# First attention of a four-layer tower: unselected keys masked by GpSimd instead of by TensorE, the value product two tiles late

## The diff under test

The mask is no longer added to the column scores, except in the block of the first 128 queries and keys. ScalarE writes the transposed mask as 32-bit integers, 1 for a selected key and 0 for another (`Relu` of mask plus 1), and GpSimd multiplies the bit patterns of the exponentials by them (`hide_unchosen`), in place. The value product runs two tiles after its exponentials (`LAG`), with three buffers `pt` in place of two. The counts and the mask tiles are formed over `(q + 1) * 128` columns instead of 512, and the term `fold` is no longer added to the row scores of tile 0.

```diff
 
         nc.gpsimd.affine_select(out=c.tri[:, :], in_=c.tri[:, :], compare_op=ALU.is_ge, fill=0.0,
                                 base=0, pattern=[[1, P]], channel_multiplier=-1)
-        for t in range(TPB):
-            cols = slice(t * T, (t + 1) * T)
-
-            nc.gpsimd.affine_select(out=c.future[:, cols], in_=c.future[:, cols], compare_op=ALU.is_ge,
-                                    fill=1024.0, base=t * P, pattern=[[-1, T]], channel_multiplier=1)
+        nc.gpsimd.affine_select(out=c.future[:, :], in_=c.future[:, :], compare_op=ALU.is_ge,
+                                fill=1024.0, base=0, pattern=[[-1, P]], channel_multiplier=1)
 
         nc.gpsimd.affine_select(out=c.before[:, :], in_=c.before[:, :], compare_op=ALU.is_gt, fill=0.0, base=0,
                                 pattern=[[1, P]], channel_multiplier=-1).then_inc(s["c_made"], 1)
...
     G4 = TPB * C
     sparse, causal = mask == "sparse", mask == "causal"
     tri = sparse or causal
+    LAG = 2 if sparse else 1
+    KEPT = sum(T - i * P for i in range(TPB))
     row, col = attention_slots(sparse, tri, B, LEAD, SHIFT_AT)
     fronted = more is not None and more.spread is not None
     scratch = nc.dram_tensor(f"{name}_scratch", [B, 2, 3, D, H, T], BF16, kind="Internal").ap()
...
             "zero", "sel", "pool", "ks", "st", "ex", "sc", "mx", "nmd", "rp", "vs", "ov", "of", "msk", "g"]
     bufs = [("xfb", CT * T, F32), ("rb", 4 * T, F32), ("hib", 4 * T, BF16), ("midb", 4 * T, BF16),
             ("lob", 4 * T, BF16), ("v", 2 * G4, F32), ("att", 2 * G4, F32), ("afb", 4 * C, F32),
-            ("qs", NG * GH * T, BF16), ("ks_", NG * GH * T, BF16), ("pt", 2 * GH * T, F32), ("selb", GH, BF16),
+            ("qs", NG * GH * T, BF16), ("ks_", NG * GH * T, BF16), ("pt", (LAG + 1) * GH * T, F32), ("selb", GH, BF16),
             ("nmf", 2 * TPB * GH, F32), ("mtb", 2 * TPB * 32, BF16), ("mrow", 2 * T, BF16),
             ("vsb", 2 * TPB * GH * 32, F32), ("osb", T, F32), ("rden", TPB * GH, F32)]
     if pre != "pe" and front is None:
...
     if then is not None:
         bufs += [("hstt", NT * 6, F32), ("top", NT, F32), ("bottom", NT, F32), ("most", 1, F32), ("warm", 1, F32)]
     if sparse:
-        bufs += [("maskb", 2 * TPB * T, BF16), ("maskt", 2 * TPB * T, BF16), ("ksr", T, F32), ("kcol", TPB, F32),
+        bufs += [("maskb", 2 * TPB * T, BF16), ("maskt", 2 * KEPT, I32), ("maska", 2 * P, BF16), ("ksr", T, F32), ("kcol", TPB, F32),
                  ("junk", P, F32), ("eq", P, F32), ("gb", TPB * T, BF16)]
     with stage(k, name, sems, bufs) as s:
         G = GH * T
...
         wb = s["wb"] if front is None else front["wb"]
         qs = [s["qs"][:, i * G:(i + 1) * G] for i in range(NG)]
         ks = [s["ks_"][:, i * G:(i + 1) * G] for i in range(NG)]
-        pt = [s["pt"][:, i * G:(i + 1) * G] for i in range(2)]
+        pt = [s["pt"][:, i * G:(i + 1) * G] for i in range(LAG + 1)]
         nm = [s["nmf"][:, i * TPB * GH:(i + 1) * TPB * GH] for i in range(2)]
         mt = [s["mtb"][:, i * TPB * 32:(i + 1) * TPB * 32] for i in range(2)]
         mrow = [s["mrow"][:, i * T:(i + 1) * T] for i in range(2)]
...
         res = h if out_mode == "h" else x
         if sparse:
             maskb = [s["maskb"][:, i * TPB * T:(i + 1) * TPB * T] for i in range(2)]
-            maskt = [s["maskt"][:, i * TPB * T:(i + 1) * TPB * T] for i in range(2)]
+            maskt = [s["maskt"][:, i * KEPT:(i + 1) * KEPT] for i in range(2)]
+            maska = [s["maska"][:, i * P:(i + 1) * P] for i in range(2)]
 
         def normed(b):
             if front is not None and (b == 0 or pre != "pe"):
...
 
         def max_width(t):
             return (t + 1) * P if tri else T
+
+        def kept(bp, kt, q0):
+            end = sum(T - i * P for i in range(kt + 1))
+            return maskt[bp][:, end - (T - q0):end]
+
+        def weights_of(n, kt):
+            return pt[(TPB * n + kt) % (LAG + 1)]
+
+        def hidden(n, kt):
+            parts = sum(GH // per_bank(i) for i in range(TPB))
+            return parts * n + sum(GH // per_bank(i) for i in range(kt + 1))
 
         class Step:
             def __init__(self, n):
...
 
                 bank = row_slot(row["cnt", b, q])
                 pe.wait_ge(s["g"], TPB * b + q + 1)
+                W = (q + 1) * P
                 for j in range(q + 1):
-                    nc.tensor.matmul(s.ps[:, bank, :], c.tri[:, :] if j == q else c.onesb[:, :],
-                                     s["gb"][:, j * T:(j + 1) * T], start=j == 0, stop=False)
-                nc.tensor.matmul(s.ps[:, bank, :], c.identb[:, :], c.future[:, q * T:(q + 1) * T],
+                    nc.tensor.matmul(s.ps[:, bank, 0:W], c.tri[:, :] if j == q else c.onesb[:, :],
+                                     s["gb"][:, j * T:j * T + W], start=j == 0, stop=False)
+                nc.tensor.matmul(s.ps[:, bank, q * P:W], c.identb[:, :], c.future[:, :],
                                  start=False, stop=True).then_inc(s["sc"], 1)
 
             def mask_transposes(b, kt):
...
                 u = row["max", x.n, t, j // per_slot]
                 bank = row_slot(u) if j % per_slot == 0 else row_bank(u)
                 o = j % per_slot * W
-                fold = sparse and t == 0
                 mm = nc.tensor.matmul(s.ps[:, bank, o:o + W], qs[x.g][0:R, j * T + t * P:j * T + (t + 1) * P],
-                                      ks[x.g][0:R, j * T:j * T + W], start=True, stop=not causal and not fold)
+                                      ks[x.g][0:R, j * T:j * T + W], start=True, stop=not causal)
                 if causal:
                     mm = nc.tensor.matmul(s.ps[:, bank, o + t * P:o + W], c.identb[:, :], c.causal[:, :], start=False,
                                           stop=True)
-                if fold:
-                    mm = nc.tensor.matmul(s.ps[:, bank, o:o + P], c.fold[:, :], c.lnm[:, 0:P], start=False, stop=True)
                 if (j + 1) % per_slot == 0:
                     mm.then_inc(s["sc"], 1)
 
...
                 bank = col_slot(u) if j % per_bank(kt) == 0 else col_bank(u)
                 o = j % per_bank(kt) * W
                 mm = nc.tensor.matmul(s.ps[:, bank, o:o + W], ks[x.g][:, j * T + kt * P:j * T + (kt + 1) * P],
-                                      qs[x.g][:, j * T + q0:(j + 1) * T], start=True, stop=not sparse)
-                if sparse:
-                    mm = nc.tensor.matmul(s.ps[:, bank, o:o + W], c.identb[:, :],
-                                          maskt[x.bp][:, kt * T + q0:(kt + 1) * T], start=False, stop=kt > 0)
-                    if kt == 0:
-                        mm = nc.tensor.matmul(s.ps[:, bank, 0:P], c.fold[:, :], c.lnm[:, 0:P], start=False, stop=True)
+                                      qs[x.g][:, j * T + q0:(j + 1) * T], start=True, stop=not sparse or kt > 0)
+                if sparse and kt == 0:
+                    nc.tensor.matmul(s.ps[:, bank, 0:P], c.identb[:, :], maska[x.bp], start=False, stop=False)
+                    mm = nc.tensor.matmul(s.ps[:, bank, 0:P], c.fold[:, :], c.lnm[:, 0:P], start=False, stop=True)
                 if (j + 1) % per_bank(kt) == 0:
                     mm.then_inc(s["st"], 1)
 
...
                 if causal:
                     pe.wait_ge(s["msk"], 2 * (TPB * x.n + kt + 1))
                 pe.wait_ge(s["ex"], exp_slot(x.n, kt, GH - 1) + 1)
+                if sparse:
+                    pe.wait_ge(s["msk"], hidden(x.n, kt))
                 for j in range(GH):
                     mm = nc.tensor.matmul(s.ps[32 * j:32 * j + 32, 7, q0:T],
                                           vs[x.par][:, (kt * GH + j) * 32:(kt * GH + j + 1) * 32],
-                                          pt[kt % 2][:, j * T + q0:(j + 1) * T], start=kt == 0, stop=kt == TPB - 1)
+                                          weights_of(x.n, kt)[:, j * T + q0:(j + 1) * T], start=kt == 0, stop=kt == TPB - 1)
                 mm.then_inc(s["ov"], 1)
 
             def maxima_to_rows(x):
...
                         columns(x_, kt, j)
                         rows_ahead(n, kt, j)
                         if j == 2:
-                            if kt:
-                                values(x_, kt - 1)
+                            if kt >= LAG:
+                                values(x_, kt - LAG)
                             elif before is not None:
-                                values(before, TPB - 1)
+                                values(before, TPB + kt - LAG)
                     if kt == SHIFT_AT and after is not None:
                         maxima_to_rows(after)
                     if kt == 2 and before is not None:
...
                     if after is None and kt == 2:
                         last_output(0)
             end = Step(CORE_STEPS - 1)
-            values(end, TPB - 1)
+            for kt in range(TPB - LAG, TPB):
+                values(end, kt)
 
             left = col_bank(col["att", B - 1, 1] + 1)
```

(37 more changed lines are left out.)

## The program it belongs to

```python
k_val = min(64, T)
key_scores = x @ Wks + bks
causal = pos[None, :] <= pos[:, None]
masked = jnp.where(causal[None], key_scores[:, None, :], -jnp.inf)
_, top_k_idx = jax.lax.top_k(masked, k_val)
top_k_idx = jnp.minimum(top_k_idx, pos[None, :, None])
sparse_k = k[bi, hi, gi]        # the chosen keys, for all 16 heads
sparse_v = v[bi, hi, gi]
logits = jnp.einsum('bhtd,bhtkd->bhtk', q, sparse_k) * scale
probs = jax.nn.softmax(logits, axis=-1)
out = jnp.einsum('bhtk,bhtkd->bhtd', probs, sparse_v)
```

## The kernel as it stood

| | before |
|---|---|
| time, median of 3 | 991.91 us (991.62 to 993.72) |
| profiled execution: its span | 1032.7 us on core 7; 1011.3 us on the shortest core |
| granted TensorE clock, core 7 / core 0 | 0.884 / 0.915 |
| TensorE busy | 914.4 us (89%) |
| VectorE busy | 678.0 us (66%) |
| ScalarE busy | 423.9 us (41%) |
| GpSimd busy | 74.3 us (7%) |

### Its profile

The page is one execution under the profiler, slowest core; times in us unless marked ns, Lnnn a source line. Parts: engine busy times, 40 slices in busy tenths (PEclk is TensorE's granted clock), DMA queues, the critical chain, the costliest instruction groups (busy, mean ns, idle before and its releaser), DMA issues. The chain is left out here.

```text
span 1032.7 us, 12923 instructions; the slowest of 8 cores (1011.3 to 1032.7 us)
## 1 busy us (share of the span) xinstructions
PE 914.4 (89%) x4469; PEld 495.7 (48%) x4469; DVE 678.0 (66%) x1711; ACT 423.9 (41%) x727; POOL 74.3 (7%) x149
## 2 busy tenths in 40 slices
PE   5997899999989999999917979979988999997786
PEld 4884354455445454444404422344465566443465
DVE  1785878687697965785987579276442677473373
ACT  0132535535535553235784427610223321555234
POOL 1101000101001010000000102010000000022100
PEclk9998888888899999888866889999998888888898
DMA  8831623222232300000000373030000000460000
GB/s 224 248 114 39 168 43 63 63 68 55 63 71 52 77 2 1 1 31 16 0 0 21 84 188 117 1 123 0 1 1 1 26 15 1 110 176 1 2 1 11
DMA packets 38053, 58.83 MB, mean 57 GB/s; under 512 B 5333, under 2 KB 27619, under 8 KB 37604
## 3 DMA queue, kind: packets, MB, share of 16 engines
q1 hardware_dynamic: 37988, 58.00, 21.9%
HBM read 45.93 MB, written 12.06 MB: 56 GB/s over the span
## 5 line engine op out<-in xcount | busy, mean ns | idle before, releaser
L1459 ACT ACTIVATE a_pt<-a_ps 128x512 f32<-128x512 f32 (+1 forms) x284 | 152.2, 572 | 159.2 <-PE a_ps L803 88.0
L783 PE MATMUL a_ps<-a_ks_,a_qs 96*128 96x512 bf16 (+3 forms) x384 | 129.3, 339 | 8.5 <-DMA a_ks_<-a_scratch 5.9
L1118 DVE CUSTOM_DVE_ANT_0 a_ps<-a_ps,a_maskb 128x128 f32<-128x128 f32 (+3 forms) x256 | 119.6, 518 | 25.1 <-PE a_ps L789 16.4
L800 PE MATMUL a_ps<-a_qs,a_ks_ 128*128 128x512 bf16 (+3 forms) x384 | 123.5, 332 | 5.3 <-DVE a_qs L1139 3.1
L821 PE MATMUL a_ps<-a_pt,a_vsb 128*32 128x512 f32 (+3 forms) x768 | 82.3, 502 | 10.5 <-POOL a_pt L1514 8.6
L141 PE MATMUL a_ps<-identb 128*128 128x512 bf16 x291 | 84.9, 407 | 2.2 <-PEq L99 2.2
L1123 DVE TENSOR_REDUCE a_nmf<-a_ps 128x1 f32<-128x512 f32 (+3 forms) x108 | 66.8, 666 | 26.4 <-PE a_ps L786 15.1
L800 PEld LDWEIGHTS a_ps<-a_qs,a_ks_ 128*128 128x128 bf16 x384 | 38.3, 101 | 88.2 <-ACT a_pt L1459 36.9
L803 PE MATMUL a_ps<-a_maskt,identb 128*128 128x512 bf16 (+3 forms) x256 | 80.6, 317 | 0.0
L690 PE MATMUL a_ps<-a_xfb,a_wqk 128*128 128x512 f32 x96 | 51.6, 688 | 8.0 <-DVE a_wks L1215 6.5
L783 PEld LDWEIGHTS a_ps<-a_ks_,a_qs 96*128 96x128 bf16 x384 | 39.9, 104 | 38.3 <-issue 11.4
(11 more groups left out here) (508 smaller groups left out, 1643.8 us busy)
## 6 DMA issues: line engine op xcount, KB each, us to landing
a_qs<-a_scratch SPq DMA_DIRECT2D x24, 192.0 KB, 3.9
a_ks_<-a_scratch SPq DMA_DIRECT2D x24, 192.0 KB, 4.5
tok_x1b<-in_xT SPq DMA_DIRECT2D x2, 2048.0 KB, 12.5
a_scratch<-a_hib SPq DMA_DIRECT2D x24, 128.0 KB
a_scratch<-a_midb SPq DMA_DIRECT2D x24, 128.0 KB
a_scratch<-a_lob SPq DMA_DIRECT2D x24, 128.0 KB
a_qs<-a_scratch SPq DMA_DIRECT2D x24, 128.0 KB, 4.7
a_ks_<-a_scratch SPq DMA_DIRECT2D x24, 128.0 KB, 4.8
```

The costliest lines, as they stand in the source:

```text
L783: mm = nc.tensor.matmul(s.ps[:, bank, o:o + W], qs[x.g][0:R, j * T + t * P:j * T + (t + 1) * P], ks[x.g][0:R, j * T:j * T + W], start=True ...
L800: mm = nc.tensor.matmul(s.ps[:, bank, o:o + W], ks[x.g][:, j * T + kt * P:j * T + (kt + 1) * P], qs[x.g][:, j * T + q0:(j + 1) * T], start ...
L1118: one = nc.vector.tensor_tensor_reduce(scores, scores, m, 1.0, -3e38, ALU.add, ALU.max, nm[x.par][:, first + jj:first + jj + 1])
L1459: nc.scalar.activation(to, copy_rows(s.ps[:, bank, 0:heads * (T - q0)], T - q0), ACT.Exp).then_inc(s["ex"], 1)
```

## Measured

Change in run time: +4.1%.

The kernel after takes 1032.67 us (median of 4 runs, 1032.43 to 1035.75) where the kernel before takes 991.76 us: ratio 1.0408, 95% interval 1.0384 to 1.0432. It is 41 us slower. The forecast was 976 us, 16 us faster, with a range up to 1008 us.

A forecast was written before the change was run, and what follows sets the result against it. TensorE was taken to bound the first attention's loop. 34 us won, minus 4 for the last four steps, 2 for the drain and 12 for steps VectorE or GpSimd ends, gave 16 us less: 976 us, range 955 to 1008.

The forecast's parts named there:

- TensorE's relief: First attention's loop: TensorE loses mask matmuls; 8 early steps at 3.0 us and 4 at 2.4 us give 34 us.
- 4,608 columns a step: Matmul columns TensorE was to lose per loop step: 2.4 us at clock 0.81, about 3.0 us with fixed parts and narrower counting.
- GpSimd's speed: Multiplications priced as additions, 1.25 us per 512 elements: GpSimd needs 12.5 to 15 us a step in the loop.
- The last four steps: Loop's last four steps, near 12.8 us, become GpSimd's and lose about 1 us each; 4 us subtracted.
- Steps that VectorE or GpSimd ends: Loop steps ended by VectorE, second limit and held up on SBUF by busy GpSimd, or by GpSimd: 12 us subtracted.
- the drain: End of the loop, after the last exponentials: 2 us subtracted from the gain.
- The way to the other side: Integer multiplication takes 1.5 times the addition; GpSimd needs 18 to 21 us a step, time 1035 us; slower given 0.24.

## Afterwards

### Why the prediction was wrong

The change moves the mask of the first attention from TensorE to GpSimd, and the kernel went from 991.8 to 1032.7 us where 976 us were forecast. The main cause: GpSimd's multiplications read SBUF at the same time as VectorE's copies and two-input instructions, and hold these up. With the mask left on TensorE and the rest of the change kept, VectorE was busy for 188 us in the loop of that attention and the loop took 228 us; with the multiplications it was 227 and 268 us. Putting memsets, which only write, in the place of the multiplications, with all waits kept, brought the loop to 232 us.

**TensorE's relief, forecast as 34 us: right in kind, twice too large.** With no masking at all the loop takes 217 us, 11 us less than with the mask on TensorE, and the narrow counting with the dropped row term is worth 6 us of the whole kernel (993.8 against 1000.0 us): 17 us together. The price was taken in part from rows at a clock of 0.81, in a profile that spans 1032.7 us and belongs to a kernel that takes 991.8. That is the smaller part of the miss: at the forecast's own 2.4 us a step for full clock, twelve steps would still win 29 us. The larger part is that less work for TensorE was counted as a shorter loop. Without the mask TensorE was busy for 25 us less (193 against 217), but the loop was only 11 us shorter, because VectorE, busy for 188 of the 217 us, stands right behind it. (The forecast's 4,608 columns a step also leave out the 512 of the row term that it lists beside them, some 3 us in all, which would have made the forecast still lower.)

**GpSimd's speed, forecast from additions as 1.25 us for 512 elements: right.** An integer multiplication of 512 elements took 1.26 us alone and 1.33 on average, one of 384 took 1.00 alone and 1.06 on average; GpSimd is busy for 202 us of a loop of 270.

**The last four steps, forecast to lose 1 us each to GpSimd: not so.** GpSimd does set their pace, but at 12.1 to 12.4 us from copy to copy of the values, with hardly any idle time, and they took 11.1 to 13.1 us with the mask on TensorE: nothing is lost there. The loss lies in the early steps (up to 23.7 us, where none took more than 20.7 with the mask on TensorE), where GpSimd does have idle time and VectorE has its comparisons.

**Steps that VectorE or GpSimd ends, forecast as 12 us: this is the step that failed.** The forecast named the collision of VectorE's two-input and copying instructions with a busy GpSimd, and gave it no row of its own. It is the largest term of the change. From the loops: multiplications replaced by memsets against the kernel as it is, 232 to 268 us, gives 36 us for a GpSimd that also reads; no work of GpSimd against memsets, 217 to 232 us, gives 15 us for waiting for its signals and for the copies it still lengthens. So 51 us stand where 12, and some of the 6 us for the last steps and the drain, were put. In the sum, -17 + 51 = +34 us; measured were 38 to 41 us, and the rest was not traced. The 36 us reach the end through TensorE: it waited 37.2 us for VectorE's maxima where it waited 14.2 with the memsets, and its granted clock, which fell to 0.50 while it stood still, was 0.89 on average in place of 0.98, so that the same 1,462 matmuls kept it busy for 215 us instead of 198. How much of these 17 us would remain without the stops was not tried. A part of the 36 us may also be that the memsets are about a fifth shorter than the multiplications, though TensorE's waits for GpSimd hardly differ (9.2 and 7.3 us).

The multiplications cost time even where nobody needs them: added to the kernel before in buffers of their own, with the mask left on TensorE and no engine waiting, they lengthened the shortest core from 980.0 to 994.8 us and VectorE's subtraction of 16 elements from 194 to 463 ns. There TensorE waited 12.1 us for the maxima and its clock hardly fell (0.98 to 1.00 in the loop), and the cost stayed at about 15 us, where masking by GpSimd costs 44 us against the mask on TensorE.

**The way to the other side, forecast at 1035 us: its time came out, its mechanism did not.** It had the multiplication take 1.5 times as long as an addition; it took as long (1.26 against 1.25 us). That 1035 us is close to the measured 1033 is chance.

The Trainium skill, "SBUF — State Buffer", section "Who interferes with whom", says that an instruction of VectorE with two SBUF inputs contends with one of GpSimd that reads SBUF and not with one that only writes, and that a copy or a cast can contend with either. The runs agree: the comparison with two SBUF inputs took 655 ns beside multiplications, 284 beside memsets and 281 with neither (the mask on TensorE), while the 16-element cast took 516, 310 and 196 ns. The same section says that an instruction with at most one SBUF input, outside the two-port modes, does not contend; VectorE's maxima, which read PSUM and one tile of SBUF, took 518 ns before and 518 after.

### What to carry to other kernels

Before work is given to GpSimd because it is idle, count not only its own time but VectorE's instructions that copy within SBUF or read two tiles of it, the small ones above all: here each could lose up to the length of a GpSimd instruction of about a microsecond. Where VectorE is nearly as busy as the busiest engine, as here, this can set the time before GpSimd's own rate does. A stop of TensorE costs more than its own length when the granted clock falls meanwhile. And before a row is used as a price, compare the profile's span with the measured time: here they differed by 4%, and over half of the loop (146 to 281 of 146 to 402 us) was at a clock of 0.81.

### What the runs showed of the hardware

- An integer multiplication by GpSimd on 32-bit elements, with one operand repeated over the heads, costs what a floating-point addition does: 1.26 us for 512 elements against 1.25 us. Multiplying a contiguous tile by itself took less: 1.08 us on average for 512 elements, against 1.33 for the masks.
- A 16-element subtraction of VectorE took 631 ns on average beside these multiplications (at most 1,197 ns), which is about the length of one multiplication, and 175 ns beside memsets. This fits a wait that goes by how long GpSimd's instruction still has, not by VectorE's own size.
- TensorE's granted clock dropped with no stretch at 0.81: in the kernel after it fell from 1.00 to 0.50 while TensorE stood still and averaged 0.89 over a loop with stops of up to 5.9 us, and it was 1.00 on the cores of the kernel with the mask on TensorE, where it was busy for 217 of 228 us.
